# Attention block on eight cores: another chain for block 4 of u, and q loaded by five transfers

## What was changed

The sums of a batch are inverted first and then multiplied by 2^15 in place, for all 8 blocks, so the scaled u carries the factor and the splits need none (before, the three f32 blocks' sums were scaled down ahead of the inversion). In the last half of u, GpSimd scales block 4 alone and signals it, and then blocks 5 to 7. Block 4's low part is subtracted by GpSimd instead of VectorE, and ScalarE makes its high part ahead of the high part of the next hidden tile instead of behind it. q's two tiles are filled by five transfers instead of eight, with the high and low rows interleaved over the partitions.

```diff
@@ sync: move_q
-                for tile, parts in ((q_mov, (0, 0, 1, 1)), (q_sta, (0, 1, 0, 1))):
-                    for group, part in enumerate(parts):
-                        sp.dma_start(tile[group * D:(group + 1) * D, b % 2, :].rearrange("d (j n) -> d j n", j=4),
-                                     kept[:, :, part, :].rearrange("j d n -> d j n")).then_inc(q_moved, 16)
+                def load(rows, source):
+                    sp.dma_start(rows[:, b % 2, :].rearrange("d (j n) -> d j n", j=4), source).then_inc(q_moved, 16)
+
+                both = kept.rearrange("j d a n -> (d a) j n")
+                load(q_sta[0:2 * D], both)
+                load(q_mov[0:2 * D], both)
+                load(q_sta[2 * D:P], both)
+                for part in range(2):
+                    load(q_mov[2 * D + 1 - part:P:2], kept[:, :, part, :].rearrange("j d n -> d j n"))
@@ tensor: attend
                             pe.wait_ge(ut_hi_done, PARTS * (b - 1) + n // HB + 1)
-                            pe.wait_ge(ut_lo_done, PARTS * (b - 1) + n // HB + 1)
+                            pe.wait_ge(fifth_lo_done if n else ut_lo_done, b)
@@ vector: invert_rowsum
-                if b and g:
-
-                    plain = rowsum[:, b % 2, SPLIT:T]
-                    dve.tensor_scalar(plain, plain, 2.0 ** -SHIFT, None, ALU.mult).then_inc(down_done, 1)
-                    dve.wait_ge(down_done, b)
-                dve.reciprocal(ut[:, b % 2, blocks, P:W], rowsum[:, b % 2, blocks].rearrange("p (t a) -> p t a", a=1)
-                               ).then_inc(inv_done, 1)
+                inverse = ut[:, b % 2, blocks, P:W]
+                sums = rowsum[:, b % 2, blocks].rearrange("p (t a) -> p t a", a=1)
+                if b == 0:
+                    dve.reciprocal(inverse, sums).then_inc(inv_done, 1)
+                else:
+
+                    dve.reciprocal(inverse, sums).then_inc(row_inv_done, 1)
+                    dve.wait_ge(row_inv_done, 2 * (b - 1) + g + 1)
+                    dve.tensor_scalar(inverse, inverse, 2.0 ** SHIFT, None, ALU.mult).then_inc(inv_done, 1)
@@ vector: low_ut
-            def low_ut(b, g):
-                blocks = split_half(g)
-                dve.wait_ge(ut_hi_done, PARTS * (b - 1) + g + 1)
-                dve.scalar_tensor_tensor(ut_lo[:, b % 2, blocks, :], ut[:, b % 2, blocks, :], 2.0 ** SHIFT,
-                                         ut_hi[:, b % 2, blocks, :], ALU.mult, ALU.subtract).then_inc(ut_lo_done, 1)
+            def low_ut(b):
+                dve.wait_ge(ut_hi_done, PARTS * (b - 1) + 1)
+                dve.tensor_tensor(ut_lo[:, b % 2, 0:HB, :], ut[:, b % 2, 0:HB, :], ut_hi[:, b % 2, 0:HB, :],
+                                  ALU.subtract).then_inc(ut_lo_done, 1)
@@ vector: loop
                 if has(c - 2):
                     invert_rowsum(c - 1, 1)
-                    low_ut(c - 1, 0)
+                    low_ut(c - 1)
                 row_max(c, 0)
                 if has(c - 2):
-                    low_ut(c - 1, 1)
                     invert_colsum(c - 2, T - 2)
@@ scalar: high_ut and loop
-                act.wait_ge(ut_done, 2 * b + g + 1)
-                act.activation(ut_hi[:, b % 2, blocks, :], ut[:, b % 2, blocks, :], ACT.Copy,
-                               scale=2.0 ** SHIFT).then_inc(ut_hi_done, 1)
+                act.wait_ge(*((fifth_ut_done, b) if g else (ut_done, 2 * b + 1)))
+                act.activation(ut_hi[:, b % 2, blocks, :], ut[:, b % 2, blocks, :],
+                               ACT.Copy).then_inc(ut_hi_done, 1)
...
                     hidden_f32(c + 1)
-                    hidden_high(c + 1)
                 if has(c - 2):
                     high_ut(c - 1, 1)
+                if has(c + 1):
+                    hidden_high(c + 1)
                 softmax(c, 0)
@@ gpsimd: scale_u and loop
-                blocks = slice(g * HB, (g + 1) * HB)
-                pool.tensor_tensor(ut[:, b % 2, blocks, 0:P], u_raw[:, blocks, :],
-                                   ut[:, b % 2, blocks, P:W].to_broadcast([P, HB, P]), ALU.mult).then_inc(ut_done, 1)
+                def scale(first, end):
+                    return pool.tensor_tensor(ut[:, b % 2, first:end, 0:P], u_raw[:, first:end, :],
+                                              ut[:, b % 2, first:end, P:W].to_broadcast([P, end - first, P]), ALU.mult)
+
+                if b and g:
+                    scale(HB, SPLIT).then_inc(fifth_ut_done, 1)
+                    scale(SPLIT, T).then_inc(ut_done, 1)
+                else:
+                    scale(g * HB, (g + 1) * HB).then_inc(ut_done, 1)
+
+            def low_fifth_ut(b):
+                pool.wait_ge(ut_hi_done, PARTS * b)
+                pool.tensor_tensor(ut_lo[:, b % 2, HB:SPLIT, :], ut[:, b % 2, HB:SPLIT, :], ut_hi[:, b % 2, HB:SPLIT, :],
+                                   ALU.subtract).then_inc(fifth_lo_done, 1)
...
                 if has(c - 2):
                     scale_u(c - 1, 1)
+                    low_fifth_ut(c - 1)
                 if has(c + 1):
                     low_hidden(c + 1)
```

More of the change, by code:

```diff
@@ L190, in gnn_block @@
         inv_done = sem("inv_done")
-        down_done = sem("down_done")
+        row_inv_done = sem("row_inv_done")
         u_raw_done = sem("u_raw_done")
@@ L210, in gnn_block @@
         ut_done = sem("ut_done")
+        fifth_ut_done = sem("fifth_ut_done")
         ut_hi_done = sem("ut_hi_done")
         ut_lo_done = sem("ut_lo_done")
+        fifth_lo_done = sem("fifth_lo_done")
         act_hi_done = sem("act_hi_done")
@@ L307, in move_q @@
                 if b >= 3:
-                    sp.wait_ge(q_moved, 8 * 16 * (b - 2))
+                    sp.wait_ge(q_moved, 5 * 16 * (b - 2))
                 sp.dma_start(kept.rearrange("j d a n -> (j d) a n"), q_parts[:, b % 2, :, :]).then_inc(q_stored, 16)
@@ L352, in energies @@
                 if b and k == 0:
-                    pe.wait_ge(q_moved, 8 * 16 * b)
+                    pe.wait_ge(q_moved, 5 * 16 * b)
                 elif k == 0:
@@ L769, in _ @@
             invert_rowsum(LAST, 1)
-            low_ut(LAST, 0)
-            low_ut(LAST, 1)
+            low_ut(LAST)
             invert_colsum(LAST - 1, T - 2)
@@ L1077, in _ @@
             scale_u(LAST, 1)
+            low_fifth_ut(LAST)
             finish(LAST - 1)
```

## The program it belongs to

```python
h = relu(layernorm(x))                       # x: (128, 128, 1024) = (batch, C, N)
def layer(x):                                # x = h, wv = wt = adj, wq: (32, 128)
    x_q = einsum('dc,bcn->bnd', wq, x)
    x_k = einsum('dc,bcn->bdn', wq, x)
    energy = einsum('bnd,bdm->bnm', x_q, x_k)
    attn = softmax(energy, axis=-1)
    attn = attn / (1e-9 + attn.sum(axis=1, keepdims=True))
    x_v = einsum('dc,bcn->bdn', wv, x) + bv[None, :, None]
    x_r = einsum('bdn,bnm->bdm', x_v, attn)
    t = einsum('dc,bcn->bdn', wt, x - x_r) + bt[None, :, None]
    t = batchnorm(t; gamma, beta, bn_mean, bn_var)
    return x + relu(t)
out = x + layer(h)
```

## Where the time went without the edit

| | |
|---|---|
| time, median of 3 runs | 361.39 us (361.39 to 361.9) |
| profiled execution, its own time | 360.57 us |
| span of the slowest core in it | 358.8 us (the cores: 356.4 to 358.8) |
| TensorE matmul busy | 337.8 us (94%) |
| ScalarE busy | 315.3 us (88%) |
| GpSimd busy | 299.9 us (84%) |
| VectorE busy | 287.8 us (80%) |
| chain that ended last | TensorE 86%, VectorE 3%, DMA 3%, GpSimd 2%, ScalarE 2%, issue 2% |

### One profiled run, no edit

How to read it: one execution, slowest core, us unless ns; L and a number is a source line. 1 busy time by engine, 2 the same in 40 slices (tenths; PEclk the granted TensorE clock), 3 DMA queues, 4 the chain that set the end, 5 groups by cost and what they waited for, 6 DMA issues and landing times.

```text
span 358.8 us, 9541 instructions; the slowest of 8 cores (356.4 to 358.8 us)
## 1 busy us (share of the span) xinstructions
PE 337.8 (94%) x3729; PEld 284.5 (79%) x3729; DVE 287.8 (80%) x660; ACT 315.3 (88%) x563; POOL 299.9 (84%) x259
## 2 busy tenths in 40 slices
PE   6756999999999999999999999999999999999995
PEld 2234798878888887888889787888988787898994
DVE  2879788888988888888988888898988887878511
ACT  1676999999999999999999999999999999979623
POOL 2663998999998998999999998999999899969601
PEclk9987999999999999999999999999999999999999
DMA  3755864737568484747558474838656460413031
GB/s 83 285 91 160 133 151 99 138 116 153 143 110 203 73 214 70 146 126 138 166 85 226 74 146 124 154 126 124 184 83 170 69 126 2 101 34 55 8 61 58
DMA packets 29134, 43.11 MB, mean 120 GB/s; under 512 B 3232, under 2 KB 21024, under 8 KB 29088
## 3 DMA queue, kind: packets, MB, share of 16 engines
q0 software_dynamic: 4320, 15.73, 28.6%
q1 hardware_dynamic: 24624, 26.68, 25.5%
q10 hardware_dynamic: 144, 0.09, 0.1%
HBM read 16.40 MB, written 26.08 MB: 118 GB/s over the span
## 4 chain that ended last, share of the span: by engine, by line
PE 86%; DVE 3%; DMA 3%; POOL 2%; ACT 2%; issue 2%; SPq 1%; POOLq 0%; DVEq 0%
PE zpsums L394 25%; PE energy L363 14%; PE zpsums L390 10%; PE zpsums L392 9%; PE zpsums L391 9%; PE bank_a L457 4%; PE bank_a L449 2%; PE bank_b L439 2%; PE bank_b L440 2%; PE bank_b L441 2%; PE bank_a L450 2%; PE bank_a L451 2%; DMA q_sta<-q_kept 2%; DMA first_sb<-in_first 1%; PE bank_b L416 1%
## 5 line engine op out<-in xcount | busy, mean ns | idle before, releaser
L587 DVE TENSOR_SCALAR_CACHE_REDUCE energy<-energy,nbeta 128x1024 f32<-128x1024 f32 x126 | 161.6, 1283 | 21.7 <-PE energy L363 21.7
L994 POOL TENSOR_TENSOR prob_pair<-wide,prob_pair 128x1024 bf16<-128x1024 f32 x75 | 159.4, 2138 | 9.6 <-ACT prob_pair L812 6.8
L390 PE MATMUL zpsums<-ut_hi,prob_pair 128*128 128x129 f16 x595 | 108.9, 222 | 2.8 <-issue 2.7
L391 PE MATMUL zpsums<-ut_lo,prob_pair 128*128 128x129 bf16 x595 | 108.9, 219 | 0.0
L392 PE MATMUL zpsums<-ut_hi,prob_pair 128*128 128x129 f16 x595 | 108.9, 220 | 0.0
L394 PEld LDWEIGHTS zpsums<-ut,prob 128*128 128x128 f32 x762 | 100.5, 191 | 9.9
L394 PE MATMUL zpsums<-ut,prob 128*128 128x129 f32 x762 | 108.3, 277 | 0.0
L800 ACT ACTIVATE wide<-energy,nbias_up 128x1024 f32<-128x1024 f32 x75 | 83.5, 1113 | 7.1 <-DVE nbias_up L592 6.0
L363 PE MATMUL energy<-q_mov,q_sta 128*128 128x512 f16 x252 | 75.8, 384 | 6.8 <-ACT prob L800 2.8
L812 ACT ACTIVATE prob_pair<-wide 128x1024 f16<-128x1024 f32 x60 | 63.6, 1060 | 0.1
L390 PEld LDWEIGHTS zpsums<-ut_hi,prob_pair 128*128 128x128 f16 x595 | 57.9, 97 | 6.2 <-issue 4.5
(11 more groups left out here) (168 smaller groups left out, 518.4 us busy)
## 6 DMA issues: line engine op xcount, KB each, us to landing
x_sb<-in_x SPq DMA_DIRECT2D x15, 512.0 KB, 5.7
out_y<-x_sb SPq DMA_DIRECT2D x15, 512.0 KB, 6.5
out_y<-hid POOLq DMA_DIRECT2D x15, 512.0 KB, 5.7
out_y<-act_t POOLq DMA_DIRECT2D x15, 512.0 KB, 5.9
q_mov<-q_kept SPq DMA_DIRECT2D x60, 64.0 KB, 4.0
q_sta<-q_kept SPq DMA_DIRECT2D x60, 64.0 KB, 3.7
q_kept<-q_parts SPq DMA_DIRECT2D x15, 128.0 KB, 2.4
x_sb<-in_x SPq DMA_DIRECT2D x2, 256.0 KB, 5.1
```

What stands on the lines that cost most here:

```text
L390: pe.matmul(z, hi, ut_hi[:, b % 2, n, :], start=(n == first), stop=False)
L391: pe.matmul(z, hi, ut_lo[:, b % 2, n, :], start=False, stop=False)
L587: lowest = dve.tensor_scalar(e_block(b, k)[:, :], e_block(b, k)[:, :], nbeta[:, :], None, ALU.mult, ALU.min, accum_out=nbias[:, k:k + 1])
L994: pool.tensor_tensor(prob_lo(b, n), wide[:, n, :], prob_hi(b, n), ALU.subtract).then_inc(pool_lo_done, 1)
```

## Timing with the edit

Run time went up by 1.8%.

| | before | after |
|---|---|---|
| time, median of 4 runs | 361.64 us (361.39 to 362.8) | 368.69 us (367.36 to 407.72) |
| ratio, 95% interval | | 1.0181 (1.0157 to 1.0205) |
| profiled execution, its own time | 360.57 us | 367.36 us |
| span of its slowest core (all cores) | 358.8 us (356.4 to 358.8) | 365.6 us (359.3 to 365.6) |

The changed kernel is 1.8% slower, about 6.6 us.

The account below looks back on a forecast made before the run. TensorE was taken to bound the kernel from first to last batch, busy 21.73 of 22 us. From 361.4 us, minus 2.7 (block 4 gaps) and 0.2 (q), plus 0.2 (new waits), it forecast 358.7 us, range 357.5 to 360.6.

Parts of the forecast that it names:

- the gaps at block 4: TensorE idles 0.27 us before the matmuls on u's block 4; ten such gaps, 2.7 us, should close.
- 0.2 (q): Fewer load issues for q: part of one 0.5 us TensorE wait for a transfer of q goes, 0.2 us.
- small new waits: An allowance of 0.2 us added to the sum of 358.5 us, with no place in the kernel named.
- what left VectorE: Block 4's low part, ending on VectorE at 199.50 just before TensorE's matmuls, moves to GpSimd and ends near 198.4.
- what GpSimd and ScalarE got: GpSimd gets about 0.5 us more per batch, with 1.8 us free in 22; ScalarE's work is only reordered.
- the 1.15 us: VectorE's low part of u's block 4, from 198.35 to 199.50, just before TensorE's matmuls on that block.
- The rival named in the prediction: ScalarE stalls at block 4's high part, 1.2 us in 14 batches, GpSimd's queue delays hidden low part: 363 us; slower: 0.06.

## Looking back

### Why the prediction was wrong: the sum had no term for the new scaling

**The main cause.** The change scales the inverted sums of blocks 0 to 3 by 2^15 in place, on VectorE, in the middle of each step. Nothing stood there before but a reciprocal. On the profiled core of the changed kernel, 8 of the 30 scalings of four sums began when no long operation of GpSimd (over 0.9 us) ran, and took 0.17 us. The other 22 began while one ran, took 0.28 to 2.11 us, and each ended 0.02 to 0.04 us after it. In the worst step a subtraction of 1024 columns on GpSimd (2.12 us) held the scaling for 2.11 us; where the scaling was added alone to the kernel before, it took 1.52 or 1.53 us in 11 of its 15 cases. The column sums and the next row maximum stand behind it on VectorE and come late, ScalarE's softmax waits for them, and TensorE for ScalarE: 7.0 us over the run for the softmax and 12.4 us at block 4 (2.7 before), where the scaling was added alone. Two runs show it from both sides. Added alone to the kernel before, the scaling took it from 362.31 to 381.96 us (1.0553). Left out of the changed kernel, with all else of the change kept, the time went from 368.69 us (1.0181 of the kernel before) to 361.87 us (0.9994).

The Trainium skill, "SBUF — State Buffer", section "Who interferes with whom", says that a `tensor_scalar` of VectorE can enter a mode which uses the port pair shared with GpSimd, and that whoever issues first holds the pair for the whole instruction while the other fully blocks. The trace agrees: 0.17 us free, up to 2.11 us beside a GpSimd operation, with the same end. Which port was held no run here shows.

**The step that failed.** The prediction added up 361.4 - 2.7 (the gaps at block 4) - 0.2 (q) + 0.2 (small new waits) = 358.7 us. It named what left VectorE (block 4's low part) and what GpSimd and ScalarE got, and gave the new order of inversion and scaling no term; that term measured about 20 us where the scaling was added alone, and the whole 6.6 us of the changed kernel went when it was left out. VectorE's busy time, 19.44 of 22 us before, says nothing of the place: in the middle of a step the row maxima of VectorE are what the softmax waits for next. The sign could be read in the trace before. VectorE's low part of block 4 (128 x 129) took 1.15 us beside GpSimd, while the same operation on four times as many columns took 0.67 us just before it, and the small one itself 0.29 us near the end of the run, with no GpSimd operation beside it. The prediction used the 1.15 us as they stood and did not ask why so small an operation took them; most of it was, by these numbers, a wait for GpSimd. The scaling of three sums in the kernel before was the same sign for the very instruction that the change adds: it ended with GpSimd's subtraction (195.52 + 0.58 = 196.10, against 196.08) and took 0.17 us only in the last batch. Its line in the trace before (count, then min, median, max in ns):

```profile
L615 DVE TENSOR_SCALAR rowsum<-rowsum x15: 169/579/1027, 52.9 to 336.7; 128x3 f32<-128x3 f32 x15
```

**What was right, and mis-sized.** That the gap before block 4's matmuls would close was right: TensorE enters block 4 without idle time. The size was off. The prediction counted the idle time of the matmul, 0.27 us, ten times, 2.7 us in all. A step is the time from one store of q to the next; with the first half's scaling left out of the change, undisturbed steps went from 20.34 to 19.90 us, 0.44 us each. In the trace before, the weight load for that matmul showed this size, 0.43 us:

```profile
199.58 0.10 PEld L390 LDWEIGHTS zpsums<-ut_hi,prob_pair 128*128 128x128 f16 x1 [0.43 <-issue]
```

Over the 13 steps from the second to the last store of q 0.44 us each would be 5.7 us. Most of it was not won: in that run those 13 steps took 263.7 us against 265.1 us before (mean of the eight cores), 1.4 us less, and the stretch behind them about 1.1 us more (54.1 against 53.0 us), from a cause that stays open. Within the 13 steps TensorE waited 2.7 us per core for q, against 0.5 us before, so the early arrival at the next energies was in part given back to q. A second part, 1.1 us per core, is idle time of the weight loads for u's blocks 0 to 3: their low part comes late where the second half's scaling, in front of it on VectorE, is held up by GpSimd. On one core, five of the six steps with that scaling at 1.38 to 1.50 us show 0.5 us of it and take 20.29 to 20.32 us. Both shares are read from the traces; no run took either away. Whether q then waits only because TensorE asks sooner was not settled either; the five transfers alone took the waits from 0.5 to 1.4 us, with the time unchanged.

**The rival named in the prediction.** The prediction's way to a slower kernel, about 363 us, was that ScalarE would come to block 4's high part before GpSimd has scaled it, and stall. It does: 6.6 us in ten waits. It was not the cause. In the changed kernel with block 4's low part back on VectorE (368.18 us), moving the high part back behind the hidden tile too raised the time to 381.45 us, since the first half's scaling then fell under GpSimd's subtraction for 1.5 us in most steps instead of in some. With the old inversion, the early high part, block 4 scaled alone and the five transfers together cost 0.5% (1.0050, interval 1.0032 to 1.0069).

**Why the change lost 6.6 us and the scaling alone 20.** In the changed kernel GpSimd is later in some steps. The first half's scaling then meets only the last 0.3 us of the operation ahead of the subtraction, a cast of 1.65 us, and gets through before the subtraction begins: 0.28 to 0.35 us in eight of thirteen steps of the core read. In the other five it falls under the subtraction and takes 1.24 to 2.11 us. This is read from where the operations stand; no run moved GpSimd alone.

**q.** The prediction gave the five transfers 0.2 us. Alone they gave nothing (0.9999, interval 0.9985 to 1.0014): five issues of 0.6 us replace eight of 0.43, and each lands later, after 5.2 to 5.6 us instead of 3.7 to 4.0. Block 4's low part on GpSimd cost nothing that could be seen either: with it back on VectorE the changed kernel took 368.18 us. The waits for q look like a cause in the profile, but behind the first step they are 2.9 us per core in the changed kernel (368.69 us) and 2.7 us with the first half's scaling left out (361.87 us).

### What to carry to other kernels

Look at the spread of one small operation before you move or add its like: if the same few columns take 0.17 us in one place and 0.6 or more in another, suspect a wait for another engine and not work, see whose operation ends with the long ones, and expect that a second such operation can pay it where it hurts. Ask of every operation that a change adds, however small, what runs on GpSimd at that moment and what stands behind it on its own engine; a share of busy time does not answer that. And a wait that shows up after a change may only be where the slack collects, so undo one part at a time before you name it.

### What the runs showed of the hardware

Not all of VectorE's small operations are held up. On the profiled core of the changed kernel the reciprocal of the same four sums took 0.170 to 0.181 us in all 30 cases, 20 of them wholly inside a long operation of GpSimd. A scaling of one number per partition took 0.153 to 0.156 us in all 75, 57 of them inside one. The scaling of four numbers took from 0.171 to 2.107 us:

```profile
L625 DVE RECIPROCAL ut<-rowsum x30: 170/176/181, 44.8 to 343.7; 128x4 f32<-128x4 f32 x30
...
L599 DVE TENSOR_SCALAR nbias_up<-nbias x75: 153/154/156, 34.4 to 336.1; 128x1 f32<-128x1 f32 x75
```
